# Two graph layers: layer 0 with x resident on chip, layer 1 with the output projection in the ring's 8th place

### What is the reference?

```python
def layer0(h, adj, a):                              # a: four vectors of 128
    alpha = full(adj.shape, -9e15)
    for k in range(4):
        s = leaky_relu(einsum('bnd,bmd->bnm', h * a[k], h), 0.2)
        alpha = where(adj == k + 1, s, alpha)       # adj holds only 0 and 1
    return einsum('bnm,bmd->bnd', softmax(alpha), h)

def layer1(x, adj, in_w, in_b, out_w, out_b):       # 4 heads of 32
    q, k, v = heads(split(x @ in_w.T + in_b))
    s = q @ k.T / sqrt(32) + where(adj[0] == 0, -1e9, 0)
    return merge(softmax(s) @ v) @ out_w.T + out_b

x = layernorm(x + layer0(x, adj, a))
x = layernorm(x + layer1(x, adj, in_w, in_b, out_w, out_b))
```

### What does the change do?

In layer 1 the projection of tile i-2 takes place 7 of the ring (counted from 0) where it had place 9: it is issued between the transposes (1,1) and (1,2), and the transpose (1,3) now comes after the first score of the next tile. VectorE's add of the residual, which reads that place, goes between the two masked maxima of head 3.

In layer 0 the split parts of x stay on chip, in a buffer of four parts for each of two graphs, from which scores take both operands; kept_xt, q, xt and their DMAs go, and the residual is read from xv. The fifth lot goes, the look-ahead is 18 tiles where it was 20, and the last graph's steps transpose no x. The DRAM mask for layer 1 is made by VectorE from the bf16 mask instead of the int32 adjacency. The order of ScalarE's first instructions changes. TensorE, VectorE and GpSimd run loops whose body holds 32 tiles of layer 0, three times, between two graphs written out.

```diff
-        lot_q = [sb(f"lot_q{j}", [D, 2, LOT * P], F32R) for j in range(LOTS)]
-        q = pair(sb, "q", [D, 2, P], F32R)
-        xt = pair(sb, "xt", [D, 2, N], F32R)
+        xq = pair(sb, "xq", [D, 4, N], F32R)
...
-                    nc.gpsimd.tensor_copy(prep[p][:, 0, :], xf[p][:])
+                    if nt == 0 and not (static(b) and b == 1):
+                        pool.wait_ge(scored, read)
+                    nc.gpsimd.tensor_copy(xq[buf][:, 0, cols], xf[p][:])
...
-                    held = static(i) and i < HELD
-                    if half == 0 and not held:
-                        pe.wait_ge(q_loaded[p], 16 * (n - HELD // 2))
-                    if half == 0 and not (static(b) and b == 0):
-                        pe.wait_ge(graph_loaded[buf], (b + buf) * (2 * GROUPS * 8))
...
+                    elif nt == 0:
+                        pe.wait_ge(prep_done, (b - 1) * NT + (half + 1) * (NT // 2))
...
-                    with pe.Fori(begin, NT // 2 - 1) as g:
-                        for p in range(2):
-                            step(b, buf, g, p, (b, buf))
...
+                def graph(b, buf, last=False):
+                    for nt in range(NT):
+                        step(b, buf, nt, start=(static(b) and b == 0 and nt == 0), last=last)
+
+                graph(0, 0)
                 with pe.Fori(0, B // 2 - 1) as two:
                     graph(two * 2 + 1, 1)
                     graph(two * 2 + 2, 0)
...
                 make_mask(1, 1, 1)
+                probabilities(0, 0, True)
                 cast_lot(2)
-                probabilities(0, 0, True)
+                make_mask(2, 0, 2)
                 cast_lot(3)
-                read_lot(LOTS - 1)
-                cast_lot(LOTS - 1)
-                make_mask(2, 0, 2)
...
                 def step(i, p, g, start, end=False):
-                    if not (static(i) and i >= TILES - 3):
+                    ahead = not (static(i) and i >= TILES - 3)
+                    if ahead and not start:
                         make_mask(i + 3, 1 - p, g + 2 + p)
...
+                    if ahead and start:
+                        make_mask(i + 3, 1 - p, g + 2 + p)
...
-                    dve.wait_ge(adj_loaded[p], 16 * n)
+                    dve.wait_ge(mask_done, i + 1)
...
-                    nc.vector.tensor_scalar(mask1[p][:], adj[p][:], 0.0, MASKED1, ALU.is_equal,
+                    nc.vector.tensor_scalar(mask1[p][:], mask[p][:], UNLINKED, MASKED1, ALU.is_equal,
...
-        WIDE, PROJECTED, SLOTS = GROUPS, 2 * GROUPS + 1, HEADS * GROUPS + 2
+        IN_RING = ((0, 0), (0, 1), (0, 2), (0, 3), "wide", (1, 0), (1, 1), "projected", (1, 2), (1, 3),
+                   (2, 0), (2, 1), (2, 2), (2, 3), (3, 0), (3, 1), (3, 2), (3, 3))
...
                     turn(i, 1, 1)
+                    if not (static(i) and i < 2):
+                        project(i - 2, bank_read(i, "projected"))
                     turn(i, 1, 2)
                     score(b, buf, nt, 3, 1)
-                    turn(i, 1, 3)
-                    if not (static(i) and i < 2):
-                        project(i - 2, copied(i, 1, 1))
                     if more:
                         score(*following, 0, 0)
+                    turn(i, 1, 3)
                     turn(i, 2, 0)
...
                     masked(i, p, 3, 0, g + 1)
-                    masked(i, p, 3, 1, g + 1)
                     if not (static(i) and i < 2):
                         add_residual(i - 2, p)
+                    masked(i, p, 3, 1, g + 1)
                     negate(i, 3)
```

More of the change, by code:

```diff
@@ L218, in _, with load_x @@
             def _(sp):
[L219 to L230, removed]
+                def load_x(i, p):
+                    if not (static(i) and i < 0):
+                        sp.wait_ge(x_turned, i + 1)
+                    sp.dma_start(x_in[p][:], row(x_tiles, (i + LEAD) % TILES)).then_inc(x_loaded[p], 16)
                 def load_adj(i, p):
@@ L308, in step @@
                         store_tail(i - LAG, (p - LAG) % 2)
[L309 to L321, removed]
+                    if not last:
+                        load_x(i, p)
                     if at is None or at < TILES - 4:
                         load_adj(i + 4, p)
[L324 to L329, removed]
+                    if at is not None and at + 1 < NT:
+                        store_mask1(at + 1)
                 def graph(b, buf, last=False):
-                    step(b, 0, 0)
-                    step(b, 0, 1)
+                    step(b, 0, 0, last)
+                    step(b, 0, 1, last)
                     late = NT // 2 - 4
@@ L339, in graph @@
                             for p in range(2):
-                                step(b, g, p)
+                                step(b, g, p, last)
                     else:
@@ L510, in turn, with values @@
                     last.then_inc(turned, 1)
-                def values(i, g, buf, start):
+                def values(i, g, b, buf, nt):
                     if g == 0:
-                        if not start:
+                        if not (static(i) and i == 0):
                             pe.wait_ge(y_done, i)
+                        if nt == 0 and not (static(b) and b == 0):
+                            pe.wait_ge(graph_loaded[buf], (b + buf) * (GROUPS * 8))
                     pe.wait_ge(pt_act, i * GROUPS + (g + 1))
@@ L521, in values, with turn_x1 @@
                     last.then_inc(av_done, 1)
-                def turn_x1(i, p):
+                def turn_x1(i, p, last=False):
                     pe.wait_ge(x1_done, i + 1)
-                    pe.wait_ge(x_copied, TILES if static(i) and i == TILES - 1 else i + 2)
+                    if last:
+                        pe.wait_ge(qk_f_done, 2 * i)
+                        pe.wait_ge(v_done, i)
+                    else:
+                        pe.wait_ge(x_copied, i + 4)
                     nc.tensor.transpose(misc[:, P:2 * P], x1v[p][:, 0, :], c["ident"][:]).then_inc(x1_turned, 1)
@@ L541, in turn_lot @@
                     pe.wait_ge(lot_loaded[j], 16)
-                    if j == LOTS - 1:
-                        pe.wait_ge(lot_lo, j)
                     for k in range(LOT):
-                        tile = xv[0][:, j * LOT + k, :] if j < GROUPS else t[1][:, k * P:(k + 1) * P]
-                        last = nc.tensor.transpose(lot_banks[j][:, k * P:(k + 1) * P], tile, c["ident"][:])
+                        last = nc.tensor.transpose(lot_banks[j][:, k * P:(k + 1) * P], xv[0][:, j * LOT + k, :], c["ident"][:])
@@ L547, in turn_lot @@
                     last.then_inc(lot_turned, 1)
-                for j in range(LOTS - 1):
+                for j in range(LOTS):
                     turn_lot(j)
                 for half in range(2):
-                    score(0, 0, 0, 0, 1, half)
-                turn_lot(LOTS - 1)
+                    score(0, 0, 0, 0, half)
+                pe.wait_ge(lot_lo, LOTS - 1)
+                turn_x(-2, 0)
                 for half in range(2):
-                    score(1, 1, 0, 0, 1, half)
-                def step(b, buf, g, p, following, start=False, end=False):
-                    i = b * NT + g * 2 + p
-                    n = b * (NT // 2) + g + 1
+                    score(1, 0, 0, 1, half)
@@ L562, in step @@
+                pe.wait_ge(x_copied, 1)
+                turn_x(-1, 1)
+                def step(b, buf, nt, start=False, last=False):
+                    i, p = b * NT + nt, nt % 2
+                    ahead = (b, buf, nt + 2) if nt + 2 < NT else (b + 1, 1 - buf, nt + 2 - NT)
+                    end = last and nt + 2 >= NT
                     if not end:
-                        score(i + 2, p, *following, n + 1, 0)
+                        score(i + 2, *ahead, 0)
                     turn(i, p, 0, start)
@@ L565, in step @@
                     turn(i, p, 1, start)
-                    if start:
-                        pe.wait_ge(lot_lo, LOTS)
-                    elif static(i) and i == 1:
-                        pe.wait_ge(x_copied, 1)
-                    else:
+                    if static(i) and i < 2:
+                        pe.wait_ge(x_copied, i + 2)
+                    elif not last:
                         pe.wait_ge(qk_f_done, 2 * (i - 1))
                         pe.wait_ge(v_done, i - 1)
-                    turn_x(p, n)
+                    if not last:
+                        turn_x(i, p)
@@ L574, in step @@
                     if not end:
-                        score(i + 2, p, *following, n + 1, 1)
+                        score(i + 2, *ahead, 1)
                     turn(i, p, 2, start)
                     if not start:
-                        turn_x1(i - 1, 1 - p)
-                    values(i, 0, buf, start)
+                        turn_x1(i - 1, 1 - p, last)
+                    values(i, 0, b, buf, nt)
                     turn(i, p, 3, start)
-                    values(i, 1, buf, start)
```

(97 more changed lines are left out.)

243 lines of the change are left out of this document (92 added, 151 removed).

### What does the profiler show before the change?

One profiled execution on the slowest core, in us unless ns is written; L12 is line 12 of the kernel. 1 busy time (PEld: TensorE's weight loads), 2 busy tenths in 40 slices (PEclk: granted clock), 3 DMA queues, 4 the chain that ended last, 5 costly groups with the idle time before them and its releaser, 6 DMA issues.

```text
span 3260.0 us, 110725 instructions
## 1 busy us (share of the span) xinstructions
PE 3163.2 (97%) x35734; PEld 2803.3 (86%) x35734; DVE 2706.7 (83%) x6167; ACT 2709.1 (83%) x3857; POOL 671.1 (21%) x1551
## 2 busy tenths in 40 slices
PE   7999999999999978999999999999999999999999
PEld 6899999999999967888888888888888888888888
DVE  6877777777777747888888888888888888888888
ACT  5677777777777748999999998999998999999998
POOL 3544444444444430000000000000000000000000
PEclk8999999999999989999999999999999999999999
DMA  7989888888888744232232232132132132132211
GB/s 243 306 250 272 234 265 249 263 260 247 266 239 273 235 131 96 68 85 67 63 82 69 62 88 68 53 92 67 57 96 65 55 92 67 53 85 73 62 53 38
DMA packets 505297, 447.14 MB, mean 137 GB/s; under 512 B 52784, under 2 KB 461872, under 8 KB 488752
## 3 DMA queue, kind: packets, MB, share of 16 engines
q1 hardware_dynamic: 505136, 445.20, 46.7%
HBM read 325.19 MB, written 119.80 MB: 137 GB/s over the span
## 4 chain that ended last, share of the span: by engine, by line
PE 52%; issue 6%; DVE 3%; ACT 1%; SPq 1%; DVEq 0%; ACTq 0%; DMA 0%; POOLq 0%; POOL 0%
PE l_ring_ L1822 25%; PE l_scores_ L1801 13%; PE l_av_ L1839 11%; DVE l_t_ L1980 2%; PE l_ring_ L1853 2%; ACT l_pt_ L1930 1%; ACT l_t_ L1925 0%; DVE l_neg_max_ L1986 0%; SPq L1681 0%; PE l_ring_ L1847 0%; SPq L1674 0%; DVE l_normed_ L2035 0%; DVE l_part_max_ L1980 0%; ACTq L1929 0%; SPq L1701 0%
## 5 line engine op out<-in xcount | busy, mean ns | idle before, releaser
L1980 DVE CUSTOM_DVE_ANT_0 l_t_<-l_scores_,l_mask_ 128x1024 f32<-128x1024 f32 x1024 | 1226.0, 1221 | 123.6 <-PE l_scores_ L1801 36.2
L1822 PE MATMUL l_ring_<-c_ident,l_t_ 128*128 128x128 f32 x8192 | 1103.5, 275 | 8.1 <-issue 6.5
L1822 PEld LDWEIGHTS l_ring_<-c_ident,l_t_ 128*128 128x128 f32 x8192 | 949.9, 141 | 182.3 <-issue 35.5
L1925 ACT ACTIVATE l_t_<-l_t_,l_neg_max_ 128x2048 f32<-128x2048 f32 x512 | 1026.8, 2006 | 65.4 <-DVE l_neg_max_ L1986 57.0
L1930 ACT ACTIVATE l_pt_<-l_ring_ 128x512 f32<-128x512 f32 x1536 | 828.7, 592 | 135.8 <-PE l_ring_ L1822 128.1
L1801 PE MATMUL l_scores_<-l_keys_,l_q_ 96*128 96x512 f32 x2048 | 731.5, 439 | 23.4 <-DMA l_keys_<-kept_stacks 20.1
L520 PE MATMUL l_av_<-l_xv_,l_pt_ 128*128 128x128 f32 x4096 | 522.1, 276 | 0.0
L1839 PE MATMUL l_av_<-l_pt_,l_v_ 128*32 128x128 f32 x16384 | 500.2, 274 | 0.2 <-ACT l_pt_ L1930 0.2
L520 PEld LDWEIGHTS l_av_<-l_xv_,l_pt_ 128*128 128x128 f32 x4096 | 490.0, 193 | 0.1
L1839 PEld LDWEIGHTS l_av_<-l_pt_,l_v_ 128*32 128x32 f32 x16384 | 431.8, 110 | 58.8 <-issue 58.8
L621 ACT ACTIVATE l_pt_<-l_blocks_ 128x512 f32<-128x512 f32 x512 | 291.9, 596 | 189.4 <-PE l_blocks_ L508 189.4
(11 more groups left out here) (91 smaller groups left out, 2241.1 us busy)
## 6 DMA issues: line engine op xcount, KB each, us to landing
l_adj_<-adj SPq DMA_DIRECT2D x128, 1024.0 KB, 6.0
l_mask_<-kept_mask SPq DMA_DIRECT2D x128, 512.0 KB, 3.3
kept_stacks<-l_qk_ SPq DMA_DIRECT2D x384, 128.0 KB, 3.6
kept_xt<-l_prep_ SPq DMA_DIRECT2D x127, 256.0 KB, 6.1
l_q_<-kept_stacks SPq DMA_DIRECT2D x1536, 16.0 KB, 1.7
l_keys_<-kept_stacks SPq DMA_DIRECT2D x96, 256.0 KB, 4.3
kept_x1v<-l_x1v_ SPq DMA_DIRECT2D x128, 128.0 KB, 4.0
l_q_<-kept_xt SPq DMA_DIRECT2D x124, 128.0 KB, 2.3
```

The source lines that it names most:

```text
L1822: last = nc.tensor.transpose(bank(slot(h, g))[:, k * P:(k + 1) * P], t[:, h, m * P:(m + 1) * P], c["ident"][:])
L1925: nc.scalar.activation(t[:, h, :], t[:, h, :], ACT.Exp, bias=neg_max[:, h:h + 1], accum_out=row_sum[p][:, h:h + 1]).then_inc(prob_done, 1)
L1980: nc.vector.tensor_tensor_reduce(out=t[:, h, cols], in0=scores[:, cols], in1=mask[p][:, cols], scale=1.0, scalar=-3.0e38, op0=ALU.add, op1 ...
```

### How fast was the old version?

| what | value |
|---|---|
| median of three runs | 3259.98 us |
| profiled execution | 3261.83 us, span 3260.0 us |
| TensorE matmul busy | 3163.2 us (97%) |
| TensorE weight load busy | 2803.3 us (86%) |
| VectorE busy | 2706.7 us (83%) |
| ScalarE busy | 2709.1 us (83%) |
| GpSimd busy | 671.1 us (21%) |
| DMA | 447.14 MB, 137 GB/s over the span |

### What happened to the run time?

Run time went down by 1.8%.

The changed kernel took 3202.52 us (median of four runs, 3201.40 to 3205.64) against 3262.35 us for the kernel before in the same comparison: a ratio of 0.9818 with a 95% interval of 0.9801 to 0.9835, or about 60 us less. The prediction, 3228 us, had the direction right and the size wrong.

What follows compares the result with a forecast made beforehand. The prediction took TensorE's own stream to bound the kernel where the change acts. Its terms summed as 3260 - 18 - 6 - 8 - 4 + 4 = 3228 us, between 3203 and 3252, with a chance of 0.87 for faster.

Steps and rivals of the forecast that it cites:

- Layer 1 was priced at 18 us: Layer 1: 18 us gained of the projection's 22.6 us of waits for ScalarE's copy of block (1,1).
- That the wait would pass to (1,3) and nearly vanish: Layer 1: the wait for (1,1) passes to transpose (1,3), which comes later by close to the 0.4 us mean wait.
- That the residual add ends in time for (2,0): Layer 1: the residual add ends well before transpose (2,0) needs the bank.
- No gain in layer 0's steady state: Layer 0, steady state: the removed stores and loads lie off TensorE's path, so nothing is gained.
- The start was priced at 6 us: Layer 0's start: 6 us gained, as ScalarE's first copy no longer stands behind the fifth lot and fourth mask.
- the emptier queue of the prediction: Layer 0's start: the DMA queues are emptier, set beside TensorE's 10.1 us wait for tiles of x; 8 us gained.
- The first graph was priced at 8 us: Layer 0: 8 us gained of TensorE's 10.1 us wait for tiles of x, through emptier DMA queues.
- The transposes of x left out of the last graph: Layer 0, last graph: 16 transposes of x no longer made, at about 0.28 us each, give 4 us.
- The long loop bodies: Instruction refills at two backward jumps of the long loops cost some 4 us.
- the row that it named as its price: Refills at the two backward jumps priced like the two 3.4 us issue waits of layer 1.
- The feared loss in every tile: Layer 0: TensorE waits on instruction fetch, 0.4 us for each of 128 tiles, 51 us, ending about 3275 us; slower 0.07.

### Why the prediction had the direction right and the size wrong

The main cause of the 60 us is layer 1's ring, three PSUM banks into which TensorE writes in turn the transposed blocks of a tile (named by head and group) and the output projection: the projection no longer waits for ScalarE's copy of block (1,1). Three moves do this together: the projection goes two places earlier, the next tile's first score goes ahead of the transpose (1,3), and VectorE's add of the residual goes between two masked maxima. With the new layer 1 alone in the old kernel the time fell from 3260.48 to 3228.03 us, and a tile of layer 1 from 15.72 to 15.38 us. The second cause is the start and first graph of layer 0. With only the mask for layer 1 made from the bf16 mask, the adjacency loads no longer behind it and ScalarE's first 16 tiles written out, the time fell from 3260.28 to 3241.07 us.

**Layer 1 was priced at 18 us and gave 33.** This is the step that failed most. The mechanism was right, a wait of the projection for the copy of (1,1), but I took its cost from the idle time ahead of matmuls, 22.6 us in 58 waits. That view shows only every second tile: there the projection started 0.99 us after the transposes ahead of it, with 0.38 us of it shown as idle, and in the tiles between it started 0.57 us after them, with nothing shown, where 0.43 us is enough after the change. The weight load of the same projection waited 48.7 us in 117 waits, 0.42 us per tile, and 0.34 us per tile came back (mean of tiles 16 to 40). The bars of TensorE's matmuls have modelled ends that cover shorter gaps. "Perfetto Trace Analysis" in the Trainium skill, section "Identifying the Most-Contended Engine", says that matmul busy time is a poor measure of how near TensorE is to its peak, since matmuls are pipelined, and names the busy share of the weight loads as one of two better ones. This case's trace agrees in one pair and not in the other. With the next tile's score moved alone, a tile took 2.5% longer than in the changed kernel (15.76 against 15.38 us), and between 1400 and 3200 us the matmuls were busy for 0.7% less (1778.7 against 1792.0 us) and the weight loads for 2.0% less (1506.3 against 1536.6 us). Between the kernels before and after, a tile differs by 2.2%, the matmuls by 1.1% (1772.1 and 1792.0 us) and the weight loads by 0.5% (1529.6 and 1536.6 us). Only the time per tile gave the size both times.

**That the wait would pass to (1,3) and nearly vanish was right**, with 0.2 us left in one wait of a transpose for ScalarE. It hangs on the next tile's score standing ahead of (1,3): with (1,3) in front of that score again a tile took 15.74 us and the kernel 3244.29 us. **That the residual add ends in time for (2,0) was right**, and it does so only because it was moved: with the add after both masked maxima a tile took 16.15 us and the kernel 3298.79 us, slower than before the change. The add in turn needs the early projection: with the projection late and the add early, VectorE stood 1.5 us per tile, a tile took 16.49 us and the kernel 3345.07 us. With only the score moved a tile took 15.76 us and the kernel 3254.50 us. All these runs keep the new layer 0, so the times of the first and the last lie below the 3260 us before, but none of the four has a layer 1 faster than the 15.72 us per tile before. The three moves are one change.

**No gain in layer 0's steady state was right.** Tiles 16 to 32 take 8.99 us each before and after, although 75 MB of DMA traffic went. A load of 448 KB per tile, added in the first graph, left tiles 0 to 16 at 143.1 us with the DMA engines 93% busy.

**The start was priced at 6 us and gave 12.** I put the 11.2 us wait of TensorE for ScalarE's first copy down to ScalarE's order. With the mask of tile 3 ahead of the first copies again, the first tile's reciprocal of the row sums moved by 1.3 us only. ScalarE had stood 9.6 us for adjacency tile 3, whose load was issued behind the second store of VectorE's mask. With the mask made from bf16 and that load moved ahead, in the old kernel, 6.8 of the 12 us came back. In that run TensorE then stood 4.7 us for a tile of x whose load took 7.6 us to land; in the changed kernel, without the loads ahead of it, the load at the same place took 2.8 us. So the emptier queue of the prediction probably has its part in the remaining 5.2 us; neither this nor the removed fifth lot was tried apart.

**The first graph was priced at 8 us, for the waits for tiles of x, and gave 13.8.** The waits were there, 9.4 us in six between 45 and 202 us, but the reason I gave, emptier DMA queues, does not carry it. With the bf16 source and the adjacency loads ahead of the mask's stores, the old kernel took 144.9 us for these tiles where it had taken 156.9, with all traffic of x in place. Before, in a stretch from 84 to 125 us, a tile of x was asked for 3.8 to 4.8 us before TensorE took it and landed after 3.6 to 4.6 us, so there was nothing to spare; in that run, from 61 to 113 us, it was asked for 6.3 us before and landed after 2.1 to 3.2 us. The one queue that issues in order stood behind VectorE's mask, whose int32 source held the adjacency buffer. That run also made the mask 0.5 us shorter on VectorE and wrote out ScalarE's first 16 tiles, and neither was tried apart, so the queue's order is the likely cause and not one shown alone.

The prediction had no term for the clock either. Behind two of the six waits for tiles of x TensorE ran for a few us at the lower of its two clock levels, 1.2 and not 2.4 GHz: the granted clock was 0.88 from 70 to 80 us and 0.91 from 160 to 180 us, against 1.00 throughout these tiles after the change. At the 8 matmuls per us of 90 to 100 us, 69 in 10.00 busy us and 122 in 17.97 are some 4 us lost, by estimate, which with the 9.4 us of waits is about the 13.8.

**The transposes of x left out of the last graph were priced at 4 us and gave about 2.** I took 0.28 us for each, the length of its bar; a tile fell from 8.989 to 8.876 us, 0.11 us, since bars overlap.

**The long loop bodies were priced at 4 us and cost about 6.** Between tiles 40 and 80 the lead over the kernel before fell from 25.5 to 19.2 us, at the two returns of the long loop. There VectorE's reciprocal waited twice, 6.5 us in all, and TensorE's score twice, 4.5 us in all, with nothing to release them in the profile. In the run with 448 KB more loaded per tile of the first graph, which has the same loops, the lead fell by 3.8 us only. The difference lies behind the second return, 748 to 752 us, in the changed kernel and in that run:

```profile
748.00:752.00 4.00, 4.00 (x16) 3.43 (x17) 2.58 (x8) 0.60 (x1) 0.92 (x3) 0.57 0.51 101
748.00:752.00 4.00, 4.00 (x31) 3.60 (x30) 3.24 (x10) 3.25 (x5) 2.23 (x7) 1.00 0.63 176
```

At a granted clock of 0.57, so for most of these 4 us at 1.2 GHz, TensorE did 16 matmuls where it did 31 at 1.00. So the returns themselves cost about the 4 us of the prediction, which is in part luck: the row that it named as its price shows two waits of 6.5 us in all, and 4 us does not follow from it. The feared loss in every tile did not come.

The sum was 3228 us, within 3203 to 3252; the measured 3202.52 lies just under it, and the two mis-sized terms, layer 1 by 15 us and the first 16 tiles of layer 0 by 12 us, make up the miss.

### What carries over to other kernels?

Where TensorE is the limit, price a recurring wait by the time between two like instructions of neighbouring tiles. The idle time ahead of matmuls can show half of it or none; the waits of the weight loads show where to search, but not all of them cost time. In a ring of banks, move the producer, the one who frees its place, and the next user together: here any two of the three moves without the third left layer 1 no faster than it was, at 15.74, 16.15 and 16.49 us per tile against 15.72. When parts are put back one by one, compare the stage that they act on, since the gain of another stage can hide a loss. Where a DMA queue issues in order, look at what stands at its head, and how long before its use a load is issued, before blaming its traffic.

### What did the runs show of the hardware that was not expected?

VectorE's mask of 128x2048 took 1221 ns (median) from int32 and 694 ns from bf16, into bf16 both times. The Trainium skill, "VectorE: DVE Perf Modes", in its section on the perf-mode tier table, gives 693 ns for such an operation on 2048 bf16 elements; the trace agrees.

DMA engines 93% busy at 290 GB/s did not by themselves slow a TensorE-bound stretch: with 448 KB more loaded per tile, TensorE was busy for all of 140 us. With the adjacency loads ahead of the mask's stores, the mask made from bf16 and all the traffic of x left, it was busy for 148.7 of 150 us, at 92% and 286 GB/s, where it had been for 140.6.

A short stand of TensorE can cost more than its length. Behind a wait of 3.2 us for a tile of x that ended at 68.1 us, the granted clock was 0.88 between 70 and 80 us, and TensorE did 69 matmuls in 10.00 busy us against 80 between 90 and 100 us. Not every stand was followed by this: behind one of 1.8 us that ended at 135.2 us the clock stayed at 1.00.
